# Two passes in one loop body on three engines of a language-model tower

**Profile.** How to read it: one execution, slowest core, us unless ns; L and a number is a source line. 1 busy time by engine, 2 the same in 40 slices (tenths; PEclk the granted TensorE clock), 3 DMA queues, 4 the chain that set the end, 5 groups by cost and what they waited for, 6 DMA issues and landing times. The chain is left out here.

```text
span 4212.3 us, 86784 instructions
## 1 busy us (share of the span) xinstructions
PE 3224.3 (77%) x21516; PEld 2729.1 (65%) x21517; DVE 3179.0 (75%) x9424; ACT 2097.3 (50%) x6246; POOL 840.2 (20%) x1094
## 2 busy tenths in 40 slices
PE   1599999675767878778787877878787787878643
PEld 0487887673766767767676776767677676767522
DVE  5668778335014888888988888898888889888998
ACT  2547457120555646556464655646465564646311
POOL 7211111010323031221303122130312213021100
PEclk9999999875878988888888888889888888888655
DMA  4223323560623232332323233232323323221000
GB/s 166 77 92 115 124 84 115 209 203 24 182 80 103 78 86 73 89 84 83 95 78 87 73 89 84 83 95 77 88 73 89 84 83 95 75 78 46 8 3 3
DMA packets 294333, 373.99 MB, mean 89 GB/s; under 512 B 32635, under 2 KB 170126, under 8 KB 290639
## 3 DMA queue, kind: packets, MB, share of 16 engines
q1 hardware_dynamic: 270479, 317.05, 25.8%
q0 software_dynamic: 18752, 43.03, 3.4%
q10 hardware_dynamic: 4608, 8.39, 0.5%
HBM read 272.93 MB, written 95.42 MB: 87 GB/s over the span
## 5 line engine op out<-in xcount | busy, mean ns | idle before, releaser
L1939 DVE MATCH_REPLACE8 tow_work<-tow_best,tow_work 128x256 f32<-128x256 f32 (+1 forms) x1856 | 984.3, 537 | 0.0
L1933 DVE MAX8 tow_best<-tow_work 128x8 f32<-128x256 f32 (+1 forms) x1856 | 928.4, 542 | 38.4 <-issue 38.4
L1662 ACT ACTIVATE tow_hid<-tow_ps_h,tow_w1r 128x128 f32<-128x128 f32 x1984 | 546.6, 379 | 381.3 <-PE tow_ps_h L1364 369.6
L1364 PE MATMUL tow_ps_h<-tow_xs,tow_w1r 128*128 128x128 f32 x3968 | 629.5, 325 | 47.1 <-issue 25.3
L1364 PEld LDWEIGHTS tow_ps_h<-tow_xs,tow_w1r 128*128 128x128 f32 x3968 | 597.7, 237 | 92.8 <-issue 55.9
L1390 PE MATMUL tow_ps_y<-w,tow_hid 128*128 x3968 | 533.2, 284 | 15.7 <-issue 11.7
L1390 PEld LDWEIGHTS tow_ps_y<-w,tow_hid 128*128 128x128 f32 x3968 | 488.1, 195 | 55.5 <-issue 48.6
L1281 POOL DMA_INDIRECT tow_yg<-scr_ys,tow_idx_back x256 | 252.0, 984 | 518.1 <-DMA scr_ys<-tow_ys 441.3
L1321 POOL TENSOR_SCALAR tow_pool_tmp<-tow_mv 128x4 f32<-128x4 f32 x16 | 3.6, 226 | 1457.1 <-DVE tow_mv L1910 1457.1
L1265 POOL DMA_INDIRECT scr_xs<-tow_xd,tow_idx_out x256 | 256.6, 1003 | 91.7 <-issue 76.1
L1763 ACT COPY tow_ch_t<-tow_ps_x 128x512 f32<-128x512 f32 (+1 forms) x192 | 101.4, 528 | 257.1 <-PE tow_ps_x L1503 253.9
(11 more groups left out here) (240 smaller groups left out, 6355.5 us busy)
## 6 DMA issues: line engine op xcount, KB each, us to landing
tow_w1r<-in_w1b SPq DMA_DIRECT2D x496, 258.0 KB
att_rel_v<-in_pv SPq DMA_DIRECT2D x128, 256.0 KB, 3.1
tow_xr<-scr_xs SPq DMA_DIRECT2D x240, 128.0 KB
scr_ys<-tow_ys SPq DMA_DIRECT2D x240, 128.0 KB, 1.9
att_xg<-scr_xt SPq DMA_DIRECT2D x64, 256.0 KB, 2.7
scr_o<-att_o_t SPq DMA_DIRECT2D x16, 1024.0 KB, 4.9
mix_og<-scr_o SPq DMA_DIRECT2D x16, 1024.0 KB, 6.6
w<-in_w POOLq DMA_DIRECT2D x1, 4608.0 KB, 17.9
```

The lines of the kernel that those rows point to most:

```text
L1364: last = mm(ps_h[n % 2][:, col(c)], w1r[:, s % RING, b, col(c)], xs[:, s % 2, col(b)], start=True, stop=True)
L1662: last = nc.scalar.activation(hid[:, s % 2, c, b * P:(b + 1) * P], ps_h[n % 2][:, c * P:(c + 1) * P], ACT.Gelu, bias=w1r[:, s % RING, b, F ...
L1933: nc.vector.max(best[:, b, :], src[b]).then_inc(sm["found"], 1)
L1939: nc.vector.match_replace(work[:, b, 0:width], best[:, b, :], src[b], GONE).then_inc(sm["cleared"], 1)
```

**Timings so far.**

| what | us |
|---|---|
| median of 3 runs | 4219.98 |
| the profiled execution, its own time | 4214.6 |
| its span in the profile | 4212.3 |
| PE busy (share of span) | 3224.3 (77%) |
| DVE busy | 3179.0 (75%) |
| ACT busy | 2097.3 (50%) |
| GpSimd (POOL) busy | 840.2 (20%) |
| mean granted TensorE clock, share of full | 0.855 |

**Task.**

```
h = h + _L0_ffn_ref(_layernorm(h))    # 16 routed experts, top 4 of 16 for each token, and 2 shared ones
h = h + _L1_attn_ref(_layernorm(h))   # 8 heads, q and k normalised, silu
h = h + _L1_ffn_ref(_layernorm(h))    # gelu(x @ patterns.T), keep top 64 of 512; gelu, keep top 128 of 256
                                      # and softmax; gelu, keep top 64 of 512; @ output_patterns
```

**Patch.** The loops of PE, ACT and DVE run over kk with two passes in one body, k = 2 kk and k = 2 kk + 1. On PE and ACT the loop ran 13 turns and now runs 6, with pass G - 2 written out behind it; on the DVE it ran 14 turns and now runs 7. `one_pass` itself, and the loops of SP and GpSimd, are as before.

```diff
@@ tensor (the same on scalar)
-            with pe.Fori(2, G - 1) as k:
-                one_pass(k, k - 1, k - 2)
+            with pe.Fori(1, G // 2 - 1) as kk:
+                for k in (kk * 2, kk * 2 + 1):
+                    one_pass(k, k - 1, k - 2)
+            one_pass(G - 2, G - 3, G - 4)
             one_pass(G - 1, G - 2, G - 3, False)
@@ vector
-            with v.Fori(2, G) as k:
-                one_pass(k, k - 1, k - 2)
+            with v.Fori(1, G // 2) as kk:
+                for k in (kk * 2, kk * 2 + 1):
+                    one_pass(k, k - 1, k - 2)
```

More of the change, by code:

```diff
@@ L1822, in _ @@
             one_pass(1, 0, None)
-            with act.Fori(2, G - 1) as k:
-                one_pass(k, k - 1, k - 2)
+            with act.Fori(1, G // 2 - 1) as kk:
+                for k in (kk * 2, kk * 2 + 1):
+                    one_pass(k, k - 1, k - 2)
+            one_pass(G - 2, G - 3, G - 4)
             one_pass(G - 1, G - 2, G - 3, False)
```

**Forecast.** The prediction took the DVE to set the tower loop's pace, standing still about 3.0 us at each turn. 4220.0 - 20.7 for seven gaps + 2 for late gathers gave about 4201 us, range 4192 to 4221.

**After the run.** The edit saved 0.69% of the run time.

The changed kernel takes 4191.57 us, the median of 8 runs (4183.39 to 4207.71); the kernel before took 4220.36 us beside it (8 runs, 4213.77 to 4224.08). The ratio is 0.9931, with a 95% interval of 0.9919 to 0.9944: 28.8 us faster, by the interval 24 to 34 us.

A forecast was written before the change was run, and what follows sets the result against it.

The forecast's parts named there:

- only the DVE's turn counts: At the tower loop's turn: the DVE's roughly 3.0 us gap counts almost fully; the PE's 1.92 us turn is hidden.
- 7 gaps of 2.95 us go: DVE tower loop: 14 turns become 7, leaving 6 of 13 back-edges, which saves 20.7 us.
- the gathers take about 2 us back: At the merge of gathered expert rows: about 2 us taken off for turns where GpSimd's gather comes last.
- the way to a slower end, by more register work: PE issue gaps ahead of L1452 loads: half a microsecond more on each of 56, 28 us, giving 4227 us; slower 0.11.
- the sum took the rest of a pass as it was: DVE tower loop: top-k rounds run almost without a hole; the sum counts only turns, 20.7 us, and gathers, 2 us.
- the plain sum: Follow-up forecasts for the DVE's loop: 3.35 us per back-edge removed, 7 giving 23 us, 12 giving 40 us.

**Why the prediction was right in its cause and too small in its size.**

**The main cause.** The kernel got 28.8 us faster, 4191.57 us where it was 4220.36, because the vector engine (DVE) no longer stands still at every pass of the tower loop. Before, it lost about 3.0 us at each of 13 back-edges, 38.4 us in all, waiting for nothing that the profile shows. With two passes in a body 6 back-edges are left, and they cost 17.9 us. This is shown, not only argued. The DVE's loop changed alone took 4183.67 us, beside 4222.04 for the kernel before; with seven passes in the DVE's body, so that one back-edge is left, it took 4170.65 us. The loops of PE and ACT changed alone took 4225.21 us. With all three changed, but the DVE held by a useless reduction of 2.81 us at each place where a turn had gone, the time was back at 4222.13 us.

**Right: only the DVE's turn counts.** The prediction held the PE's own turn of 1.92 us for hidden, since the PE waits some 10 us later for work that hangs on the DVE. At the boundary inside a body the PE's turn went, and its later wait stayed at 9.89 us, 9.93 before. The run with the loops of PE and ACT alone shows that no gain lies in them, for the ACT too.

**Right: 7 gaps of 2.95 us go.** 20.7 us were forecast, and the turns cost 20.5 us less. Seven new pauses of 0.27 us in the middle of a pass take 1.9 us of this back, so that 18.6 us less of this idle time are in the trace.

**Right in size: the gathers take about 2 us back.** The merge, which adds the gathered expert rows, waited 0.3 us for them before and 2.0 us after. The size was a guess, and it holds for this kernel only: with the DVE's loop alone it is 5.0 us, with seven passes in the body 8.3 us.

**Fallen: the way to a slower end, by more register work.** The pass number as twice a loop variable was feared to cost register instructions, above all ahead of the PE's loads in the attention's score units. Those gaps did not grow: 46.5 us in 51 gaps, 49.5 us in 55 before. The program executes fewer instructions, 86409 where it was 86784.

**Failed: the sum took the rest of a pass as it was.** The prediction said that the DVE works almost without a hole apart from the turn, and its sum had no term for the other holes. But in the 14 passes the DVE stood 308.1 us of 2578.9 us waiting for the PE, and 12.2 us in two small pauses (the merge between its own parts, and one of 0.2 us a pass at `tow_mv`). Both move when the turns go. Each kernel over its own 14 passes, in us; the last column is the time at half clock, from the trace's records of the granted clock, which is either full or half:

| kernel | the 14 passes | idle at the turns, with the pauses of 0.27 | two small pauses | for the gathers | for the PE, five places | at half clock |
|---|---|---|---|---|---|---|
| before | 2578.9 | 38.4 | 12.2 | 0.3 | 308.1 | 677.7 |
| the change | 2556.1 | 19.8 | 7.1 | 2.0 | 307.4 | 651.5 |
| DVE's loop alone | 2545.5 | 19.7 | 7.1 | 5.0 | 294.1 | 620.4 |
| seven passes on the DVE | 2536.6 | 4.5 | 4.5 | 8.3 | 298.7 | 618.4 |
| PE and ACT alone | 2583.7 | 39.2 | 12.2 | 0 | 312.6 | 679.1 |
| reduction in the turns' place | 2583.0 | 18.7, and 7 x 2.9 for the reduction | 7.1 | 0 | 317.2 | 672.2 |

In each row these terms give the difference from the kernel before to within 1 us. For the change they are 18.6 + 5.1 - 1.7 + 0.7 = 22.7 us, and the passes got 22.8 us shorter. The prediction's sum had 20.7 - 2 = 18.7 us; what it lacks there are the small pauses, which it put at nothing. In the other kernels the waits for the PE do not stay either. With the DVE's loop alone they are 14.0 us shorter, and the 14 passes 33.4 us, where the plain sum had 23. With seven passes they are 9.4 us shorter, of which the gathers take back 8.0; the 14 passes are 42.3 us shorter, where the plain sum had 40. With the reduction the waits for the PE are 9.1 us longer than before, although the small pauses are as short as after the change. They took up what the pauses gave, so no run shows that the pauses are worth 5.1 us of the kernel's time.

What moves the waits for the PE is likely its clock. The two kernels in which they are shortest have the least time at half clock. Within the trace of the change, a pass of 178.7 us has a mean clock of 0.90, and the DVE waits 13.2 us for the PE in the score units; a pass of 189.3 us has 0.83, and it waits 22.8 us. It is not a strict rule: the change as a whole has 26 us less at half clock than before and all but the same waits, 307.4 us.

The two traces are 23.4 us apart and the medians 28.8 us. The other 5 us are in no trace: the execution of before that was traced, 4214.6 us, was 5.8 us faster than the median of its kernel. Its mean clock, 0.855, was no higher than that of other executions of this kernel (0.853 to 0.858), so the clock does not explain it. The other kernels are compared with the same trace, so a like part of their gains (38 us with the DVE's loop alone, 51 us with seven passes) is in no trace either. With the change the slower executions have the lower clocks: 4207.7 us at 0.856, 4184.1 us at 0.860.

**What stays open.** No run changed the clock alone; that it sets the waits for the PE is read from the traces. In all kernels with a hole of about 3 us in every pass (before, PE and ACT alone, the reduction) most passes took 184.1 to 184.7 us, although their instructions differ; what holds them there was not tried. Nor is it settled whether the loops of PE and ACT cost something. Alone they hint at 0.1%, with an interval that begins at nothing. The DVE's loop alone, at most 4188.3 us in its 4 runs, lies below six of the 8 runs of the change, but the intervals of the two gains overlap (25 to 44 us, 24 to 34 us).

**What to carry to other kernels.**

Look in the waits for an engine's first instruction of a loop body with idle time ended by "issue" and a count of one less than the loop's turns: that is the price of the back-edge, here 3.0 us. Here it counted only on the engine on whose chain the others wait. Several passes in one body on that engine alone brought 38 us of 4222 with 7 of 13 back-edges gone and 51 us with 12 gone, and the other engines' loops could stay as they were. When a shorter hole moves engines against each other, the waits between them do not stay as they were: leave room in the range for that, and for the granted clock, upwards and downwards.

**What the runs showed of the hardware that was not expected.**

A taken back-edge of the loop cost the DVE 2.8 to 3.2 us (3.9 us for the one that is left with seven passes in a body), and the PE 1.9 to 2.4 us in the kernel before. In the DMA view of 2612 to 2617 us of the kernel before, around one such turn, the queues that carry instructions move packets; in the same 5 us around the boundary inside a body of the kernel after, 2602.6 to 2607.6 us, they move none:

```profile
q14 instruction: 3, 0.02, 1.6%
q8 instruction: 1, 0.02, 1.2%
```

Over the program these two queues moved 5.51 MB before (2.93 and 2.58) and 4.93 MB with the change (2.69 and 2.24), with 375 instructions fewer:

```profile
q8 instruction: 164, 2.69, 0.3%
q14 instruction: 275, 2.24, 0.2%
```

So fewer turns also fetch less code, which fits a fetch at each turn; that the 3.0 us are this fetch is not shown, since no run took the fetch alone. The Trainium skill has it so in "Runtime: NRT & Kernel Launch", under instruction fetch mechanics: a taken branch to code outside the pages held on chip has to fetch it by DMA before the engine goes on. It gives no time for this stall.

The other surprise is how far the executions of one kernel lie apart, together with the clock: with the reduction on the DVE the ten runs go from 4213.6 us at a mean granted clock of 0.857 to 4237.2 us at 0.852. In other kernels here the two hang together loosely: the ten runs with the loops of PE and ACT changed alone go from 4220.2 us at 0.856 to 4231.2 us at 0.856.
